# Score stacks on 64-row strips of the array, with exponent and maximum matmuls of opposite strips issued in turn

## The diff under test

Each head's stack has its own strip: rows 0 to 51 for even heads, 64 to 115 for odd ones, each with 48 product rows, a mask row and three maximum rows. The query stack has one copy for a pair of heads instead of two. The rows that hold ones are set by filling the stacks with a 32-bit word that reads as two bf16 ones, on VectorE, instead of by transfers. The maximum rows take six transfers for three in each half of a batch. The maximum matmuls of a head's turn belong to the pair's other head, and they stand between the exponent tiles: tile 0, maximum, tile 1, other work and weighing, tile 2, maximum, tile 3.

```diff
-MASK_ROW = 2 * PROWS
+STRIP = 64
+MASK_ROW = PROWS
...
-        QS = sb("QS", [P, NSET, PAIRS, 2, S], BF16)
+        QS = sb("QS", [P, NSET, PAIRS, S], BF16)
...
                 for c in range(3):
-                    dst = QS[MAX_ROW + c:MAX_ROW + c + 1, st, s0:s0 + PAIRS // 2, :, :]
-                    eng.dma_start(dst.rearrange("c s h q -> c (s h) q"), mT[HH * c:HH * (c + 1), half, :])\
-                       .then_inc(s_mr, 16)
+                    for hp in range(2):
+                        row, src = STRIP * hp + MAX_ROW + c, HH * c + HH // 2 * hp
+                        eng.dma_start(QS[row:row + 1, st, s0:s0 + PAIRS // 2, :], mT[src:src + HH // 2, half, :])\
+                           .then_inc(s_mr, 16)
...
                 if not path.general:
+                    h ^= 1
                     wait(eng, s_mx, n - 1)
...
-                eng.matmul(ps_s[k % 2][:, 0:WKEYS], QS[0:MAX_ROW, path.set_of(b), h // 2, h % 2, P * q:P * (q + 1)],
-                           path.ks(b, i)[0:MAX_ROW, h // 2, :], start=True, stop=True).then_inc(s_sc, 1)
+                r = STRIP * (h % 2)
+                eng.matmul(ps_s[k % 2][:, 0:WKEYS], QS[r:r + MAX_ROW, path.set_of(b), h // 2, P * q:P * (q + 1)],
+                           path.ks(b, i)[r:r + MAX_ROW, h // 2, :], start=True, stop=True).then_inc(s_sc, 1)
...
-                for t in range(4):
+                for t in tiles:
                     ins = eng.matmul(dst[0:TILE + 1, S * t:S * (t + 1)],
-                                     path.ks(b, i)[0:SROWS, h // 2, TILE * t:TILE * t + TILE + 1],
-                                     QS[0:SROWS, st, h // 2, h % 2, :], start=True, stop=not path.general)
+                                     path.ks(b, i)[row:row + SROWS, h // 2, TILE * t:TILE * t + TILE + 1],
+                                     QS[row:row + SROWS, st, h // 2, :], start=True, stop=not path.general)
...
-                ins.then_inc(s_st, 1)
+                if 3 in tiles:
+                    ins.then_inc(s_st, 1)
...
                     for h in range(H):
-                        score_for_exp(padded, b, h // 4, h % 4)
+                        score_for_exp(padded, b, h // 4, h % 4, tiles=[0])
                         if b + 1 < B:
                             score_for_max(padded, b + 1, 2 * h)
+                        score_for_exp(padded, b, h // 4, h % 4, tiles=[1])
...
                         group = (b, h // 4 - 1) if h >= 4 else (b - 1, 3)
                         if group[0] >= 0:
                             weigh_v(padded, *group, tiles=[h % 4])
+                        score_for_exp(padded, b, h // 4, h % 4, tiles=[2])
                         if b + 1 < B:
                             score_for_max(padded, b + 1, 2 * h + 1)
+                        score_for_exp(padded, b, h // 4, h % 4, tiles=[3])
...
-            clear_q(0)
-            clear_q(1)
+            half = KSa.shape[1] // 2
+            eng.memset(KSa[:, 0:half].bitcast(F32), ONES2).then_inc(s_fill, 1)
+            eng.memset(QS[:, :, :, :].rearrange("p t s q -> p (t s q)").bitcast(F32), ONES2).then_inc(s_fill, 1)
 
             moments(padded, 0)
-            clear_q(2)
+            eng.memset(KSa[:, half:2 * half].bitcast(F32), ONES2).then_inc(s_fill, 1)
```

More of the change, by code:

```diff
@@ L62 @@
 FAR = 1.0e30
+ONES2 = 1.0019378662109375
 SKIP = 1.0e6
@@ L117, in flamingo_kernel @@
         tok = sb("tok", [P, NTT], F32)
-        ones_row = sb("ones_row", [3, KPAD], BF16)
         zero_row = sb("zero_row", [1, KPAD], BF16)
@@ L241, in flamingo_kernel @@
         s_fill = sem("stacks_filled")
-        s_rowpat = sem("row_patterns_made")
+        s_rowpat = sem("zero_row_made")
         s_const = sem("stack_constants_written")
@@ L431, in stack_k @@
                 for hp in range(2):
-                    eng.dma_start(dst[PROWS * hp:PROWS * (hp + 1), :, :], src[hp])\
+                    eng.dma_start(dst[STRIP * hp:STRIP * hp + PROWS, :, :], src[hp])\
                        .then_inc(s_ks[i if path.general else st], 16)
@@ L453, in stack_q @@
                 for hp in range(2):
-                    eng.dma_start(QS[PROWS * hp:PROWS * (hp + 1), st, :, hp, :], src[hp]).then_inc(s_qs[st], 16)
+                    eng.dma_start(QS[STRIP * hp:STRIP * hp + PROWS, st, :, :], src[hp]).then_inc(s_qs[st], 16)
             def max_rows(path, b, half):
@@ L472, in expert_weights @@
                 eng.dma_start(W3S[:, e, :, :], w3[e].rearrange("(k p) d -> p k d", p=P)).then_inc(s_expw, 16)
-            def q_ones():
-                eng.dma_start(QS[MASK_ROW:MAX_ROW].rearrange("c t s h q -> c (t s h) q"),
-                              ones_row[0:1, 0:S].unsqueeze(1).broadcast_to([1, NSET * H, S])).then_inc(s_const, 16)
             eng.dma_start(wraw[:, 1, :], w_k).then_inc(s_w, 16)
@@ L487, in _ @@
             load_x()
[L489 to L495, removed]
             spread_k(padded, 0, 0)
             spread_q(padded, 0)
+            eng.wait_ge(s_fill, 3)
             stack_k(padded, 0, 0)
@@ L505, in _ @@
                 eng.wait_ge(s_kbias, 1)
-                eng.dma_start(every[MASK_ROW:MAX_ROW, :, 0:WKEYS],
-                              keybias[:, :].unsqueeze(1).broadcast_to([1, NSET * PAIRS, WKEYS])).then_inc(s_const, 16)
+                for row in (MASK_ROW, STRIP + MASK_ROW):
+                    eng.dma_start(every[row:row + 1, :, 0:WKEYS],
+                                  keybias[:, :].unsqueeze(1).broadcast_to([1, NSET * PAIRS, WKEYS])).then_inc(s_const, 16)
                 spread_k(padded, 1, 0)
@@ L530, in _ @@
             with eng.Else():
-                eng.dma_start(quarters[MASK_ROW:MAX_ROW], zero_row[:, 0:quarter].unsqueeze(1)
-                              .broadcast_to([1, 4 * PAIRS, quarter])).then_inc(s_const, 16)
+                quarter = (SK + 3) // 4
+                quarters = KSa[:, :].rearrange("p (s k) -> p s k", k=quarter)
+                eng.wait_ge(s_rowpat, 1)
+                for row in (MASK_ROW, STRIP + MASK_ROW):
+                    eng.dma_start(quarters[row:row + 1], zero_row[:, 0:quarter].unsqueeze(1)
+                                  .broadcast_to([1, 4 * PAIRS, quarter])).then_inc(s_const, 16)
                 eng.wait_ge(s_ctxT_ps, 1)
@@ L634, in max_parts @@
                 src = (rowmax[:, :, :] if path.general else wmax[:, b % 2, :, :])[:, :, HH * half:HH * (half + 1)]
-                c.next(eng.tensor_scalar(mrest[:, 0], src, -1.0, None, ALU.mult))
+                c.next(eng.tensor_scalar(mrest[:, 0].rearrange("p q (j s) -> p q j s", j=2),
+                                         src.rearrange("p q (s j) -> p q j s", j=2), -1.0, None, ALU.mult))
                 c.next(eng.tensor_copy(mparts[:, half, :, 0, :], mrest[:, 0]))
@@ L840, in copy_mT @@
                 if not path.general:
-                    wait(eng, s_mr, 48 * (2 * b + half - 1))
+                    wait(eng, s_mr, 96 * (2 * b + half - 1))
                 eng.activation(mT[:, half, :], ps_m[0:3 * HH, 0:S // 2].bitcast(BF16), ACT.Copy).then_inc(s_mT, 1)
@@ L1048, in score_for_max @@
                         eng.wait_ge(s_qs[b % NSET], 32 * (b // NSET + 1))
-                    eng.wait_ge(s_const, 48)
+                    eng.wait_ge(s_const, 32)
                 if not path.general:
+                    h ^= 1
                     wait(eng, s_mx, n - 1)
@@ L1067, in first_scores_for_max @@
                     eng.wait_ge(s_mx, 2 * (h - 1))
+                r = STRIP * (h % 2)
                 for q in range(QT):
-                    eng.matmul(ps_t[h % 2][:, 512 * q:512 * q + WKEYS], QS[0:MAX_ROW, 0, h // 2, h % 2, P * q:P * (q + 1)],
-                               padded.ks(0, 0)[0:MAX_ROW, h // 2, :], start=True, stop=True).then_inc(s_sc, 1)
+                    eng.matmul(ps_t[h % 2][:, 512 * q:512 * q + WKEYS], QS[r:r + MAX_ROW, 0, h // 2, P * q:P * (q + 1)],
+                               padded.ks(0, 0)[r:r + MAX_ROW, h // 2, :], start=True, stop=True).then_inc(s_sc, 1)
             def turn_max(b, half, free):
@@ L1079, in turn_max, with score_for_exp @@
                 ins.then_inc(s_mT_ps, 1)
-            def score_for_exp(path, b, r, j):
+            def score_for_exp(path, b, r, j, tiles=range(4)):
                 u, i = r // path.nw, r % path.nw
@@ L1085, in score_for_exp @@
                 n = 16 * path.nw * b + k
[L1086 to L1094, removed]
-                for t in range(4):
+                if 0 in tiles:
+                    if path.general:
+                        if k == 0:
+                            eng.wait_ge(s_mr, 192 * (b + 1))
+                    elif h % HH == 0:
+                        eng.wait_ge(s_mr, 192 * b + 96 * (h // HH + 1))
+                    if k >= 2 or not path.general:
+                        wait(eng, s_ex, n - 1)
+                dst, st, row = ps_t[k % 2], path.set_of(b), STRIP * (h % 2)
+                for t in tiles:
                     ins = eng.matmul(dst[0:TILE + 1, S * t:S * (t + 1)],
```

(17 more changed lines are left out.)

## The computation

```python
x = x + jnp.tanh(g_xattn[0]) * attention(layernorm(x), ctx, ctx, mask, w_q, w_k, w_v, w_o)
x = x + jnp.tanh(g_ffn[0]) * moe(layernorm(x), Wg, bg, W1, W2, W3)   # 8 experts, top 2, capacity 320
# attention, per batch and head:
scores = jnp.einsum('bhqd,bhkd->bhqk', Q, K) / jnp.sqrt(jnp.float32(dk))
scores = jnp.where(mask == 0, -1e9, scores)
out = jnp.einsum('bhqk,bhkd->bhqd', jax.nn.softmax(scores, axis=-1), V)
```

## Baseline

| | before |
|---|---|
| median of 3 runs | 395.67 us (391.65 to 395.86) |
| span of the profiled execution | 392.4 us |
| TensorE busy | 328.0 us (84%) |
| VectorE busy | 219.3 us (56%) |
| ScalarE busy | 190.3 us (48%) |
| GpSimd busy | 171.3 us (44%) |

### Profiler output for the unedited kernel

The page is one execution under the profiler, slowest core; times in us unless marked ns, Lnnn a source line. Parts: engine busy times, 40 slices in busy tenths (PEclk is TensorE's granted clock), DMA queues, the critical chain, the costliest instruction groups (busy, mean ns, idle before and its releaser), DMA issues. The chain is left out here.

```text
span 392.4 us, 7316 instructions
## 1 busy us (share of the span) xinstructions
PE 328.0 (84%) x2536; PEld 198.8 (51%) x2536; DVE 219.3 (56%) x566; ACT 190.3 (48%) x299; POOL 171.3 (44%) x405
## 2 busy tenths in 40 slices
PE   0805859999999999999999999998728599999940
PEld 0502415555666666655656655554413367777730
DVE  6563667778778778878878788721130033222210
ACT  1201106776777767777677676784301023333220
POOL 4531303301416726536446247172447034466644
PEclk9965557999999999999999999996866999999985
DMA  4972376842734634535615702020000321212221
GB/s 123 256 155 29 114 150 131 207 100 88 162 80 138 138 78 159 120 76 164 125 42 164 155 20 87 17 88 18 1 18 12 76 65 15 20 17 25 22 20 11
DMA packets 48818, 34.18 MB, mean 87 GB/s; under 512 B 4497, under 2 KB 45143, under 8 KB 48775
## 3 DMA queue, kind: packets, MB, share of 16 engines
q1 hardware_dynamic: 41511, 29.76, 30.3%
q0 software_dynamic: 3968, 2.53, 5.0%
q10 hardware_dynamic: 3296, 1.37, 1.7%
HBM read 20.32 MB, written 13.95 MB: 87 GB/s over the span
## 5 line engine op out<-in xcount | busy, mean ns | idle before, releaser
L852 ACT ACTIVATE probs<-ps_t 101x1024 f32<-101x1024 f32 x128 | 130.9, 1024 | 60.1 <-PE ps_t L1096 59.3
L1413 DVE TENSOR_REDUCE wmax<-ps_s 128x1 f32<-128x401 f32 x224 | 125.7, 570 | 36.6 <-PE ps_s L1054 33.4
L1117 PE MATMUL ps_o<-probs,VSf 100*32 100x256 f32 (+1 forms) x1024 | 83.8, 398 | 1.0 <-ACT OT L860 0.9
L1096 PE MATMUL ps_t<-QS,KSa 100*101 100x256 bf16 x512 | 80.4, 280 | 0.5 <-DVE wmax L1419 0.5
L1054 PE MATMUL ps_s<-KSa,QS 97*128 97x401 bf16 x224 | 76.3, 341 | 0.9 <-DVE wmax L1413 0.8
L1096 PEld LDWEIGHTS ps_t<-QS,KSa 100*101 100x101 bf16 x512 | 62.2, 132 | 14.6 <-issue 6.7
L782 POOL DMA_INDIRECT out_dram<-probs,slot_to x24 | 36.5, 1521 | 27.9 <-ACT probs L977 18.8
L1054 PEld LDWEIGHTS ps_s<-KSa,QS 97*128 97x128 bf16 x224 | 21.7, 97 | 47.3 <-DVE wmax L1413 24.0
L1658 DVE TENSOR_TENSOR probs<-ps_t,probs 128x320 f32<-128x320 f32 x32 | 15.7, 492 | 44.5 <-ACT probs L969 44.5
L969 ACT ACTIVATE probs<-ps_t 128x320 f32<-128x320 f32 x32 | 14.0, 438 | 53.4 <-PE ps_t L1324 53.4
L635 POOL TENSOR_SCALAR mrest<-wmax 128x16 f32<-128x16 f32 x16 | 4.3, 271 | 80.6 <-issue 59.2
(11 more groups left out here) (161 smaller groups left out, 382.3 us busy)
## 6 DMA issues: line engine op xcount, KB each, us to landing
KSa<-kspread SPq DMA_DIRECT2D x16, 300.8 KB, 5.2
QS<-qspread SPq DMA_DIRECT2D x16, 192.0 KB, 3.5
kspread<-kparts SPq DMA_DIRECT2D x8, 300.8 KB
W1S<-in_L_ffn_W_dram SPq DMA_DIRECT2D x8, 256.0 KB
W2S<-in_L_ffn_W_dram SPq DMA_DIRECT2D x8, 256.0 KB
W3S<-in_L_ffn_W_dram SPq DMA_DIRECT2D x8, 256.0 KB
kspread<-kparts SPq DMA_DIRECT2D x8, 200.5 KB
probs<-in_mask_1x1xSxS_ik_dram SPq DMA_DIRECT2D x1, 1601.0 KB, 9.7
```

Of the source, the lines that this page charges most:

```text
L852: eng.activation(probs[0:TILE + 1, (4 * r + j) % 8, :], ps_t[(4 * r + j) % 2][0:TILE + 1, :], ACT.Exp, scale=SCALE).then_inc(s_ex, 1)
L1096: ins = eng.matmul(dst[0:TILE + 1, S * t:S * (t + 1)], path.ks(b, i)[0:SROWS, h // 2, TILE * t:TILE * t + TILE + 1], QS[0:SROWS, st, h // ...
L1117: ins = eng.matmul(ps_o[VCOL * j:VCOL * (j + 1), 0:S], path.vs(b, i, t)[0:d, VCOL * h:VCOL * (h + 1)], probs[0:d, (4 * r + j) % 8, S * t:S ...
L1413: eng.tensor_reduce(wmax[:, b % 2, k % 2, k // 2:k // 2 + 1], ps_s[k % 2][:, 0:WKEYS], AX.X, ALU.max)\
```

## Measured

Slower: a run takes 42.2% more time than it did.

The changed kernel takes 561.78 us (median of four runs, 560.57 to 562.44) where the kernel before takes 395.09 us on the same chip: a ratio of 1.4216, with a 95% interval of 1.4141 to 1.4291. That is 166.7 us more, where some 7 us less was forecast, and far outside the range of 368 to 406 us.

What follows compares the result with a forecast made beforehand. TensorE was taken to set the pace at 1.72 us a head. 395.7 - 38 (overlap) + 29 (exponent waits) + 4 (transfers) = 391, taken as 388 us because part of the wait hides side work; 8 times in 10 within 368 to 406.

Steps and rivals of the forecast that it cites:

- The overlap: Attention heads: maximum matmuls run in the other strip beside exponent matmuls, saving 0.34 us a head, 38 us over 112 heads.
- The late scores: Weighing at heads 0, 4, 8 and 12: TensorE waits 0.9 us for the exponent, 32 times, adding 29 us.
- Six transfers for three: Maximum rows, before a half's first exponent: 1.9 us more issuing, perhaps half a microsecond's stall a batch, adding 4 us.
- The strongest way to the other side: Attention: strips overlap little, half of the 38 us is lost, exponent waits stay whole; ends near 410 us.

## Afterwards

### Why the prediction was wrong

**The main cause is TensorE's clock, which the prediction did not weigh.** It took every duration from rows at 2.4 GHz and counted on that clock after the change. But a matmul on a 64-row strip has 52 or 49 rows where those before had 100 or 97, and with these the granted clock of the attention was 0.51 to 0.54, mostly at the lower level of 1.2 GHz. Of the 172 us that the attention grew by, TensorE is busy for 106 us longer at that clock, and 66 us are waits (worked out below). With the strips alone, in the order of before, TensorE was busy for 50.00 of 50 us at a clock of 0.50, and the kernel took 530.8 us against 395.8. With the overlap of strips removed from that kernel the clock stayed at 0.50 (573.6 us). With the strips in the order of before, and only the exponent matmuls made to read 116 rows, the clock went to 1.00 and the time to 442.5 us. So neither idle time nor two strips at once is needed to hold the clock down; the strips are enough.

What it is about the strips stays open. The run with 116 rows changed both the number of rows and the confinement to one strip, and it too was at 0.50 for the first 34 us of its attention, with TensorE busy; which number of rows would have been enough was not tried. Pauses bear on it as well, but they are not the whole: with TensorE idle for 37 to 41 us of 200 in each, the clock was 0.52 in the changed kernel, 0.86 with its order on stacks of 100 rows, and 0.99 in the changed kernel with full-array matmuls added.

The Trainium skill, page "TensorE: Matmul & The Clock Gate" (Part 1), says that the default clock is the half rate and that activity releases it. The strips in the order of before are at odds with reading that as time spent busy: no idle time in 50 us, and half the clock.

**The overlap: right, in mechanism and in size.** The prediction took two maximum matmuls a head off TensorE's path, 38 us. Stretches that cover the attention, first of the kernel before, then of the changed one (length, busy us of TensorE, weight loads, VectorE, ScalarE and GpSimd, granted clock):

```profile
59.00:250.00 191.00, 190.12 (x1775) 113.60 (x1775) 153.22 (x406) 139.10 (x197) 85.56 (x247) 0.99 0.45 115
250.00:280.00 30.00, 28.06 (x246) 15.36 (x245) 8.02 (x41) 20.09 (x27) 12.76 (x41) 0.83 0.13 39
```

```profile
58.00:100.00 42.00, 33.07 (x205) 14.41 (x207) 20.43 (x44) 17.21 (x23) 6.96 (x20) 0.54 0.46 98
100.00:438.00 338.00, 280.06 (x1779) 121.57 (x1775) 143.42 (x396) 136.92 (x196) 88.74 (x258) 0.52 0.23 57
438.00:451.00 13.00, 11.26 (x84) 4.18 (x76) 1.66 (x11) 4.67 (x7) 6.21 (x21) 0.51 0.01 2
```

Busy time multiplied by the clock gives an estimate of the work at 2.4 GHz: 190.1 x 0.99 + 28.1 x 0.83 = 211.5 us before, and 33.1 x 0.54 + 280.1 x 0.52 + 11.3 x 0.51 = 169 us after. About 42 us of work did vanish, near the 38 forecast; the clocks have two digits, so the 42 is good to a few us. But 169 us at half the clock are 324 us busy, 106 us more than the 218 of before, and the 69 us that TensorE idles in this stretch, 66 more than before, are the other part; the two make 172 us, where the whole kernel lost 167.

The Trainium skill, page "TensorE: Matmul & The Clock Gate" (Part 3), says that matmuls in different row groups run at the same time, starting within about 4 ns of each other. The trace agrees as far as its 0.01 us go: an exponent tile and a maximum matmul are both shown as starting at 205.12 us.

**The late scores: right in kind, far too small.** The prediction had TensorE wait for an exponent in four heads of each sixteen, 0.9 us each, 29 us. It overlooked the small matmuls of other batches that stand in nearly every turn. Seven kinds of them need a PSUM bank that ScalarE copies out, and ScalarE does its copies one by one between the exponents, so an exponent that starts late delays the copy behind it. The changed kernel waits 59.3 us in 52 waits for such copies: 19.0 us in 15 of them before the weighing, where the prediction looked, and 40.3 us in 37 before other matmuls. With the new order alone, on the stacks of before, the kernel took 508.6 us, 113 more, with TensorE idle for 41 of 200 us and the clock at 0.86. Part of these 113 us is thus clock too, and how much was not separated. With tiles 2 and 3 and their maximum matmul moved ahead of the weighing in the changed kernel, it took 474 to 494 us, 68 to 88 us less, with the clock at 0.67 instead of 0.52: the late scores cost waits, and clock with them.

Order and strips together cost 167 us, less than the sum of what each costs alone, 113 and 135 us; each of the two brings a lower clock, so they need not add up, and the shares were not separated. Adding two 512-column matmuls of the full array to each turn of the changed kernel made it 85 us faster (476.8 us) at a clock of 0.99, which shows both parts: the clock given back, and the waits left.

**Six transfers for three: no cost seen.** The prediction gave 4 us for them. Each issue took 0.57 us, and no engine is shown to wait for them.

**The strongest way to the other side** was named as strips that overlap little, which would end near 410 us. They do overlap; the loss came from the clock, for which the prediction had no term, and from waits that it put too low.

### What to carry to other kernels

Before a tuned stack of matmuls is cut into row strips, ask what the granted clock will be: here, with matmuls of 49 and 52 rows in the old order, TensorE stood at 1.2 GHz for 50 of 50 us without being idle, and in the changed kernel the 42 us that the overlap took off the work could not pay for such a clock. Scores that another engine must work on belong ahead of work that does not depend on them; and a delay of one engine's result is to be followed through that engine's own queue, to every copy that stands behind it.

### What the runs showed of the hardware

- Busy time alone does not tell the granted clock: 0.50 at 50.00 of 50 us busy with exponent tiles of 52 rows, 1.00 at 50.00 of 50 us with tiles of 116 rows; and with 116 rows it had been 0.50 before, from 60 to 94 us, at 33.66 of 34 us busy.
- With 52-row tiles the clock did rise now and then, and fell again behind a pause of TensorE: in the strips with the order of before from 233.2 to 243.4 us and from 325.4 to 335.6 us, behind pauses of 0.96 and 1.39 us. With full-array matmuls in every turn it was 0.99 although TensorE idled 39 us of 200.
- A matmul on the other strip need not wait for older ones. With the strips in the order of before, the first maximum matmul of a turn is issued behind four exponent tiles, but the timeline has it start 0.01 us behind the first of them:

```profile
202.57 0.41 PE L1097 MATMUL ps_t<-QS,KSa 52*101 52x256 bf16 x1
...
202.58 0.51 PE L1053 MATMUL ps_s<-KSa,QS 49*128 49x401 bf16 x1
...
202.78 0.84 PE L1097 MATMUL ps_t<-QS,KSa 52*101 52x256 bf16 x3
```

- Going from 49-row maximum matmuls to 116-row tiles and back is not free: 0.09 and 0.13 us at 2.4 GHz (from maximum to exponent tiles 0.27 us instead of 0.18, from the tiles to the next maximum 0.57 instead of 0.44). The Trainium skill, page "TensorEngine Tiling (Array Packing)" (Key Properties), says that a change of the tiling mode drains the engine. The trace is in keeping with that; it shows the extra time and not the drain itself.
